# First attention of a two-layer block on 8 cores: exponentials kept in PSUM, probability parts transposed by DMA instead of by TensorE

### What does this kernel compute?

```python
q = heads(hidden_states @ Wq.T + bq)
k = heads(hidden_states @ Wk.T + bk)
v = heads(hidden_states @ Wv.T + bv)
q = apply_rope(q)
k = apply_rope(k)
scores = jnp.einsum('bhqd,bhkd->bhqk', q, k) / jnp.sqrt(jnp.asarray(HEAD_DIM, q.dtype))
scores = jnp.where(causal[None, None], scores, jnp.finfo(scores.dtype).min)
weights = jax.nn.softmax(scores, axis=-1)
context = jnp.einsum('bhqk,bhkd->bhqd', weights, v)
merged = context.transpose(0, 2, 1, 3).reshape(B, S, INNER)
return merged @ Wo.T + bo
```

### What does the change do?

In the first attention the query tiles are put together in six groups (A1, B1, C1, A2, B2, C2), each in one of three slots of PSUM (2, 2 and 1 banks). The exponentials are written in place, over the scores in PSUM. ScalarE copies the whole group out as float16 high parts and VectorE subtracts for the low parts, both not yet transposed and next to each other in SBUF. One DMA transpose for a group, issued by SP, then turns its high and low parts, 2n blocks of 128x128 float16 (72 blocks for a head). TensorE's 36 float32 transposes a head are gone, and with them the two PSUM banks that took them; a slot of scores comes free only when the low parts have been made. GpSimd now scales each later head's weights and makes their low parts, as two operations of 768 columns, where VectorE had three of 256. ScalarE makes the high parts in one operation of 768 columns instead of three. Swaps are two DMAs of 256 KB for a pair of projections instead of four of 128 KB; head 0 makes its swap on VectorE, without a DMA. The order of work on every engine is written anew. The number and shape of the matmuls are otherwise as before, and the other stages are unchanged but for how the raw weights of the next stage are loaded and quantised in pieces.

```diff
...
+    ORDER = [7, 6, 0, 1, 5, 4, 2, 3]
+    PLACE = {t: p for p, t in enumerate(ORDER)}
+    TILES = {"A1": (7,), "B1": (6, 0), "C1": (1,), "A2": (5,), "B2": (4, 2), "C2": (3,)}
+    BLOCKS = {g: sum(t + 1 for t in tiles) for g, tiles in TILES.items()}
+    BEFORE = {"A1": ("A2", 1), "A2": ("A1", 0), "B1": ("B2", 1), "B2": ("B1", 0), "C1": ("C2", 1), "C2": ("C1", 0)}
+    SLOT_BANK = {"A": 0, "B": 2, "C": 4}
+    SLOT_BLOCKS = {"A": 8, "B": 8, "C": 4}
+    FIRST_OF_HALF = {"A1": 0, "C2": 1}
+    LAST_OF_HALF = {0: "B1", 1: "B2"}
+    LAST_SCORE = "B2"
+
+    TOTAL_AT = 7
...
+    WORK = {0: [("P", 2, 1), ("O", 0, -1), ("V", 0, 1), ("O", 1, -1), ("O", 2, -1)],
+            1: [("P", 3, 1), ("O", 3, -2), ("P", 1, 2), ("P", 0, 2), ("V", 1, 1)]}
...
+        parts = {s: sb(f"parts_{s}", [P, 2 * n * P], F16) for s, n in SLOT_BLOCKS.items()}
+        pt = {g: sb(f"pt_{g}", [P, 2 * n, P], F16) for g, n in BLOCKS.items()}
...
+                def turn(u, g):
+
+                    if not exists(u):
+                        return
+                    sp.wait_ge(plo_done[g], u + 1)
+                    wait(sp, ctx_made[g], u)
+                    sp.dma_start_transpose(pt[g][:, :, :], parts[g[0]][:, 0:2 * BLOCKS[g] * P]).then_inc(turned[g], 16)
...
+                def unit(k):
+
+                    turn(k - 1, "B2")
+                    turn(k, "C1")
+                    swap(k + 1, 1)
+                    turn(k, "A1")
+                    if 0 <= k < 3:
+                        raw.load(sp, 2 * k, 2 * k + 1)
+                    turn(k, "B1")
+                    turn(k, "C2")
+                    swap(k + 2, 0)
+                    if 3 <= k + 4 < NU:
+                        load_head(sp, k + 4)
+                    turn(k, "A2")
+                    if 0 <= k < 3:
+                        raw.load(sp, 2 * k + 1, 2 * k + 2)
+                    if k == 3:
+                        raw.load(sp, 6, 7)
...
+                def cross(i):
+
+                    _, crossed_rows, times_cos, turned_rows = turning(0, i)
+                    pool.wait_ge(sin_done[i], 1)
+                    pool.wait_ge(cos_ready[i], 1)
+                    pool.tensor_tensor(turned_rows, times_cos, crossed_rows, ALU.subtract).then_inc(rope_ready[i], 1)
...
+                def weight_scale(u):
+
+                    if not 2 <= u < NU:
+                        return
+                    pool.wait_ge(w_loaded[u % 2], 16 * (u // 2 + 1))
+                    pool.tensor_scalar(w_raw[:, u % 2, :, :, :], w_raw[:, u % 2, :, :, :], W_SCALE, None, ALU.mult).then_inc(w_scaled, 1)
+
+                def weight_low(u):
+
+                    if not 2 <= u < NU:
+                        return
+                    pool.wait_ge(whi_ready, u - 1)
+                    pool.tensor_tensor(w_lo[:, u % 2, :, :, :], w_raw[:, u % 2, :, :, :], w_hi[:, u % 2, :, :, :], ALU.subtract).then_inc(wlo_ready, 1)
+
...
+                def unit(k):
+
+                    rope_turn(k + 1, 0)
+                    rope_turn(k + 1, 1)
+                    low_after(k + 1, 0)
+                    weight_low(k + 2)
+                    low_after(k + 1, 1)
+                    rope_turn(k + 1, 3)
+                    rope_turn(k + 1, 2)
+                    low_after(k + 1, 3)
+                    low_after(k + 1, 2)
+                    weight_scale(k + 3)
...
-                def turn(u, b, p):
-
-                    pe.wait_ge(exp_done, 8 * u + p + 1)
-                    for at, j0, j1 in chunks(p):
-                        wait(pe, pt_lo_done, NC * u + at - 1)
-                        for j in range(j0, j1):
-                            last = pe.transpose(c.psum[:, turned_bank(at), (j - j0) * P:(j - j0 + 1) * P],
-                                                prob[p % 2][:, (p // 2) % 2, j * P:(j + 1) * P], c.ident[:, :])
-                        last.then_inc(turned, 1)
...
+                def score(u, g):
+
+                    if not exists(u):
+                        return
+                    b = u % 2
+                    for i in (0, 2) if g[0] == "C" else range(4):
+                        pe.wait_ge(qk_ready[i], u + 1)
+                    if (u, g) == (0, "B1"):
+                        pe.wait_ge(v_ready[0], 1)
+                        pe.wait_ge(v_ready[1], 1)
+                    before, ago = BEFORE[g]
+                    wait(pe, plo_done[before], u + 1 - ago)
+                    if (u, g) == (TOTAL_AT, "C2"):
+                        pe.wait_ge(ternary.total_read, 1)
+                    if (u, g) == (TOTAL_AT, "C1"):
+                        ternary.total(pe, beside_scores)
+                    for t, at, n in columns(g):
+                        rows = slice(t * P, (t + 1) * P)
+                        for a, e in spans(at, at + n):
+                            for m, (qq, kk) in enumerate(((hi[0], hi[1]), (hi[0], lo[1]), (lo[0], hi[1]))):
+                                last = pe.matmul(slot(g)[:, a:e], qq[:, b, rows], kk[:, b, a - at:e - at], start=(m == 0), stop=(m == 2 and e < at + n))
+                        last = pe.matmul(slot(g)[:, at + n - P:at + n], c.ident_b[:, :], c.mask_qk, start=False, stop=True)
+                    last.then_inc(scored[g], 1)
+
+                def context(u, g):
+
+                    if not exists(u):
+                        return
+                    b = u % 2
+                    pe.wait_ge(turned[g], 16 * (u + 1))
+                    if g in FIRST_OF_HALF:
+                        half = FIRST_OF_HALF[g]
...
+                    n = BLOCKS[g]
+                    for t, at, _ in columns(g):
+                        p = PLACE[t]
+                        dst = c.psum[:, 5, (p % 4) * P:(p % 4 + 1) * P]
+                        for j in range(t + 1):
+                            for m, (vv, low) in enumerate(((v_hi, 0), (v_lo, 0), (v_hi, 1))):
+                                last = pe.matmul(dst, vv[:, b, j, :], pt[g][:, low * n + at // P + j, :], start=(j == 0 and m == 0), stop=(j == t and m == 2))
+                    last.then_inc(ctx_made[g], 1)
...
+                def unit(k):
+
+                    score(k, "A1")
+                    context(k - 1, "B1")
+                    proj(k + 1, 2)
+                    score(k, "B1")
+                    proj(k + 1, 3)
+                    score(k, "C2")
+                    context(k - 1, "C2")
+                    context(k - 1, "A2")
+                    out(k - 1, 0)
+                    out(k - 2, 3)
+                    context(k - 1, "B2")
+                    score(k, "A2")
+                    vals(k + 1, 0)
+                    proj(k + 2, 1)
+                    score(k, "B2")
+                    out(k - 1, 1)
+                    proj(k + 2, 0)
+                    context(k, "A1")
+                    context(k, "C1")
+                    out(k - 1, 2)
+                    vals(k + 1, 1)
...
-                def turned_hi(u, b, p):
-
-                    for at, j0, j1 in chunks(p):
-                        act.wait_ge(turned, NC * u + at + 1)
-                        if j0 == 0:
-                            wait(act, ctx_made, 8 * u + p - 3)
-                        act.activation(pt_hi[p % 2][:, (p // 2) % 2, j0 * P:j1 * P], c.psum[:, turned_bank(at), 0:(j1 - j0) * P],
-                                       ACT.Copy).then_inc(pt_hi_done, 1)
...
+                def exponent(u, g):
+
+                    if not exists(u):
+                        return
                     b = u % 2
...
+                    act.wait_ge(max_done[g], u + 1)
+                    for t, at, n in columns(g):
+                        p = PLACE[t]
+                        last = act.activation(slot(g)[:, at:at + n], slot(g)[:, at:at + n], ACT.Exp,
+                                              bias=nmax[:, b, p:p + 1], accum_out=rowsum[:, b, p:p + 1])
+                    last.then_inc(exp_done[g], 1)
+
+                def prob_hi(u, g):
+
+                    if not exists(u):
+                        return
+                    act.wait_ge(exp_done[g], u + 1)
+                    before, ago = BEFORE[g]
+                    wait(act, turned[before], 16 * (u + 1 - ago))
+                    act.activation(part(g, 0), slot(g)[:, 0:BLOCKS[g] * P], ACT.Copy).then_inc(phi_done[g], 1)
+
...
+                def cross(i):
+
+                    j, ch = PROJ[i]
+                    dve.wait_ge(proj_made[i], 1)
+                    dve.wait_ge(bias_ready, 1)
+                    half = P // 2
+                    for to, of in ((slice(0, half), slice(half, P)), (slice(half, P), slice(0, half))):
+                        last = dve.scalar_tensor_tensor(out=turning(0, i)[1][to], in0=projected(0, i)[of], scalar=head_bias[of, j, 0:1],
+                                                        in1=sin[of, ch * BANK:(ch + 1) * BANK], op0=ALU.add, op1=ALU.mult)
+                    last.then_inc(sin_done[i], 1)
...
-                def turned_lo(u, b, p):
-
```

(137 more changed lines are left out.)

730 lines of the change are left out of this document (284 added, 446 removed).

### What does the profiler show before the change?

One profiled execution on the slowest core, in us unless ns is written; L12 is line 12 of the kernel. 1 busy time (PEld: TensorE's weight loads), 2 busy tenths in 40 slices (PEclk: granted clock), 3 DMA queues, 4 the chain that ended last, 5 costly groups with the idle time before them and its releaser, 6 DMA issues. The chain is left out here.

```text
span 705.1 us, 15444 instructions; the slowest of 8 cores (695.1 to 705.1 us)
## 1 busy us (share of the span) xinstructions
PE 630.9 (89%) x5928; PEld 457.4 (65%) x5928; DVE 549.8 (78%) x1111; ACT 410.8 (58%) x888; POOL 322.4 (46%) x263
## 2 busy tenths in 40 slices
PE   6698999999999999999999999886896678499796
PEld 5456877877877877777777677674465533244395
DVE  6668888888888978988888988677868878777245
ACT  5366766766667667666666676553745325065533
POOL 1354635735735645555456356104914499400010
PEclk9889999999999999999999999999998669699989
DMA  8841221221221321321212212002200130000000
GB/s 246 213 113 25 69 68 33 69 68 31 69 68 28 73 63 22 84 53 32 68 35 65 46 29 50 1 1 65 53 1 8 54 134 2 0 1 2 1 1 16
DMA packets 25675, 36.32 MB, mean 52 GB/s; under 512 B 8129, under 2 KB 13826, under 8 KB 25602
## 3 DMA queue, kind: packets, MB, share of 16 engines
q1 hardware_dynamic: 25602, 35.33, 20.1%
HBM read 18.00 MB, written 0.26 MB: 26 GB/s over the span
## 5 line engine op out<-in xcount | busy, mean ns | idle before, releaser
L531 POOL TENSOR_TENSOR a_swp<-a_swp,a_sin 128x512 f32<-128x512 f32 x60 | 77.1, 1285 | 61.0 <-DMA a_swp<-a_lin 61.0
L982 DVE TENSOR_REDUCE a_nmax<-psum 128x1 f32<-128x1024 f32 (+7 forms) x128 | 95.6, 747 | 3.2 <-PE psum L648 3.2
L833 ACT ACTIVATE a_prob_big<-psum,a_nmax 128x1024 f32<-128x1024 f32 (+1 forms) x64 | 61.0, 953 | 61.1 <-DVE a_nmax L982 59.5
L535 POOL TENSOR_TENSOR a_rope<-a_swp,a_cosd 128x512 f32<-128x512 f32 x60 | 80.3, 1338 | 4.7
L976 DVE TENSOR_TENSOR a_pt_lo_big<-psum,a_pt_hi_big 128x512 f16<-128x512 f32 (+3 forms) x128 | 69.3, 582 | 11.7 <-ACT a_pt_hi_big L827 11.7
L675 PE MATMUL psum<-a_pt_hi_big,a_v_hi 128*128 128x128 f16 x416 | 73.0, 219 | 1.4 <-issue 1.0
L675 PE MATMUL psum<-a_pt_lo_big,a_v_hi 128*128 128x128 f16 x416 | 73.0, 219 | 0.0
L675 PE MATMUL psum<-a_pt_hi_big,a_v_lo 128*128 128x128 f16 x416 | 73.0, 219 | 0.0
L1987 ACT ACTIVATE a_prob<-psum 128x1024 f32<-128x1024 f32 (+3 forms) x64 | 39.3, 652 | 55.3 <-PE psum L1946 36.3
L647 PE MATMUL psum<-a_k_hi,a_q_hi 128*128 128x384 f16 (+1 forms) x192 | 63.2, 329 | 7.6 <-POOL a_q_lo L542 7.6
L542 POOL TENSOR_TENSOR a_q_lo<-a_rope,a_q_hi 128x512 f16<-128x512 f32 x30 | 34.8, 1160 | 71.3 <-ACT a_q_hi L802 71.3
(11 more groups left out here) (284 smaller groups left out, 1942.9 us busy)
## 6 DMA issues: line engine op xcount, KB each, us to landing
a_swp<-a_lin SPq DMA_DIRECT2D x124, 128.0 KB, 2.4
a_w_raw<-in_L_attn_Wqkv_dram SPq DMA_DIRECT2D x16, 384.0 KB, 3.8
a_wo_raw<-in_L_attn_Wo_dram SPq DMA_DIRECT2D x1, 2048.0 KB
f_raw<-in_L_ffn_w_dram SPq DMA_DIRECT2D x2, 704.0 KB, 6.7
x<-in_x_dram SPq DMA_DIRECT2D x2, 512.0 KB, 5.7
a_rope_tab<-in_rope_dram SPq DMA_DIRECT2D x2, 512.0 KB, 6.9
f_raw<-in_L_ffn_w_gate_dram SPq DMA_DIRECT2D x1, 1024.0 KB, 5.7
f_raw<-in_L_ffn_w_up_dram SPq DMA_DIRECT2D x1, 1024.0 KB, 7.8
```

The costliest lines, as they stand in the source:

```text
L531: eng.tensor_tensor(swapped_rows, swapped_rows, sin[:, ch * BANK:(ch + 1) * BANK], ALU.mult).then_inc(sin_done, 1)
L535: eng.tensor_tensor(turned_rows, swapped_rows, times_cos, ALU.add).then_inc(rope_ready, 1)
L833: act.activation(prob[p % 2][:, (p // 2) % 2, 0:BLOCKS[p] * P], scores_row(p), ACT.Exp, bias=nmax[:, b, p:p + 1], accum_out=rowsum[:, b, p ...
L982: dve.tensor_reduce(nmax[:, b, p:p + 1], scores_row(p), AX.X, ALU.max, negate=True).then_inc(max_done, 1)
```

### How long did it take before?

| what | value |
|---|---|
| time, median of 3 runs (range) | 707.79 us (705.62 to 708.6) |
| the profiled execution: its time, its span | 706.94 us, 705.1 us |
| spans of the 8 cores | 695.1 to 705.1 us |
| busy over the whole span, slowest core: PE, PEld, DVE, ACT, POOL | 630.9, 457.4, 549.8, 410.8, 322.4 us |
| moved by DMA on that core | 36.32 MB, mean 52 GB/s |

### What was expected?

PE was taken to bound the head loop, before and after: 4.0 us a head less, 63 us over 16 heads, minus 1 to 1.5 us a head for waits and some microseconds of drain, gain about 46 us: 662 us, range 640 to 725.

### Did it help?

The edit saved 10.3% of the run time.

The changed kernel takes 636.26 us (median of 4 runs, 631.18 to 671.1) against 708.09 us before: ratio 0.8968, 95% interval 0.8896 to 0.904, a gain of 72 us.

A forecast was written before the change was run, and what follows sets the result against it.

The forecast's parts named there:

- TensorE binds the loop, with no idle time: Head loop: PE has no idle time, 31.00 of 31.00 us, and still bounds after the change at about 22.5 us a head.
- The transposes take 0.11 us each, 4.0 us a head, 63 us in all, all on the path: Head loop, PE: removing 36 transposes a head saves 0.11 us each, 4.0 us a head, 63 us over 16 heads.
- 1 to 1.5 us a head for waits and some microseconds for a longer drain: Head loop and its end: loss granted against the saving, leaving a gain of about 46 us.
- slots held for five steps: Head loop, PSUM: a slot of scores is held through five steps, so less slack everywhere; part of the waits granted.
- 26.5 us a head now: Head loop before: 84 row operations adding to y in 278 us, counted as 16 for each head, make 26.5 us.
- Some microseconds for a longer drain: After the last head: the drain gets longer by some microseconds, granted as a loss.
- VectorE 20 us, GpSimd 18 us a head, transfers fit: Head loop after: DVE 22.6 to 20 us, POOL about 14 to 18 us, all transfers 16 us within 22.5 us.
- The way to the other side: DMA transposes at a third of the swaps' pace bound the loop at 37 us, near 875 us; chance of slower 0.24.
- the 10 us of the forecast: DMA engines: transposes of 2.36 MB a head take 10 us of a head at about 235 GB/s.

### Why was the prediction right in its direction and too cautious in its size?

**The main cause.** The gain of 72 us needs two things at once: TensorE no longer makes 36 float32 transposes a head, and the new structure can use the time that this sets free. With as many transposes put back into the new kernel, where no engine reads what they write, the time went from 636 to 690 us: 54 us (57 us by the ratios to before, 0.8968 and 0.977) are TensorE's own time. With the transposes taken out of the old kernel and its order kept, it took 696 to 704 us, against 707 us: the same relief was worth almost nothing there, as the period, the time from one head to the next, fell only from 26.85 to 26.51 us. What held it there were two links of waits between ScalarE, VectorE and TensorE: with both undone, the old kernel without transposes took 655 to 665 us. The remaining 16 to 18 us of the gain are what the new structure gives with the transposes' time still there (690 us, ratio 0.977).

**"TensorE binds the loop, with no idle time": right, yet only half of the truth.** It was full before, and it is full after (87.91 of 88 us). But a second limit stood 0.3 us below, which a row of a full TensorE can't show. In the old order each query tile ran to and fro between ScalarE and VectorE (high parts, low parts, the maximum of a later tile, its exponential, the next high parts), and TensorE stood in the same ring, as it had to wait until the low parts were out of a PSUM bank. These are two links. In the old kernel without transposes, the period was 26.5 us with both of them, 25.5 with the maximum taken ahead of the low parts on VectorE (688 us), 26.5 with TensorE out of the hand-over (709 us), and 24.0 with both undone (655 to 665 us): 1.05 and 0 us alone, 2.5 us together. The new kernel has neither in that form: ScalarE makes the high parts from the slot of the scores without TensorE, TensorE waits for low parts only before the next scores of a slot, and VectorE takes the maximum of the next group ahead of the low parts of an earlier one. ScalarE's waits for maxima fell from 36 to 3.3 us in 176 us. What separates 24.0 from 22.8 us was not isolated; VectorE was 92% busy there, and whether its load is the rest was not tried.

**"The transposes take 0.11 us each, 4.0 us a head, 63 us in all, all on the path": right for a head, a little high for the sum, and on the path only by way of the new order.** The early heads went from 26.85 to 22.81 us, 4.04 us each. The sum came to 54 us: between the first high part of the context and that of the third last head the transposes put back cost 50.6 us (347.84 against 297.21), in the last 2.5 heads only 5.4 us of about 10, and ahead of the first one nothing (it starts at 61.62 us without them, at 60.09 us with them).

**"1 to 1.5 us a head for waits and some microseconds for a longer drain", and nothing for what the new order brings by itself: the step that failed.** The 63 us of the transposes were cut by 17 us for fear of strict orders and of slots held for five steps, and the forecast gain was 46 us. Both terms were mis-sized. In the loop there is no such loss: the new period, 22.81 us, is that of the new kernel with the transposes put back (26.77 us) less 36 times 0.11 us, and TensorE is busy for 87.91 of 88 us. Of the 17 us, 6 to 9 were in fact missing (54 to 57 us measured against 63), ahead of the first head and in the last 2.5 heads, as just said. The larger miss is the term put at nothing: the new order brought 16 to 18 us by itself, about 6 in the late heads and 12.5 at the end, as the next two points show. Together they are the 26 us between the forecast and the result. The sum was also not what its words say: 1 to 1.5 us for each of 16 heads are 16 to 24 us, so that 17 us took the low end and left about nothing for the drain.

**"26.5 us a head now": too low.** Row operations that add to y were counted over a window of 278 us, with 16 for each head. The kernel makes one for each query tile, eight a head, and the 84 counted give 26.5 us only with eight (16 would give 53). The window also reached into the last heads, which follow each other faster. The starts of one step that each head has once in a half give 26.85 us early and 27.86 us in the six heads that also quantise, where VectorE has 2.5 us of it in one lump (0.61 and 1.91 us). After, these heads take 22.92 us, with 1.4 to 1.5 us at each of two places. That is 6 us more of gain, and the new kernel with the transposes put back has it too (26.77 us in these heads). That the smaller lumps are the reason was read from the trace and not tried. The share of TensorE's busy time, 98 to 99% there before, had hidden the loss: a matmul of 128 columns is shown as 0.22 us long where the next one starts after 0.055 us, so that short gaps are covered.

**"Some microseconds for a longer drain": the wrong sign.** From the high part of the context in the first half of the third last head to the last one it took 62.1 us before (415.65 to 477.72) and 44.2 us after (358.83 to 403.07), 17.8 us less. With the transposes put back, the new kernel took 49.6 us for this stretch (407.93 to 457.52), so 12.5 us come from its structure and 5.4 us from the transposes. TensorE was busy for 3.3 to 5.0 of each 5 us between 450 and 480 us before: with no next heads to project, it had nothing to fill the ring's waits with. That this is the reason was read from the trace and not tried.

**"VectorE 20 us, GpSimd 18 us a head, transfers fit": right.** Measured are 20.5 us for VectorE (79.18 of 88 us, times 22.81; 21.7 us in the late heads) and 18.3 us for GpSimd. The transfers fit, but with a share of 0.95 where 16 of 22.5 us, 0.71, were forecast. With half of the transposed bytes left out the time was the same, 635 us, so the DMA engines don't bind. How fast the transposes ran can only be estimated from shares. Ordinary transfers before ran at 54 GB/s for a share of 0.23, 235 GB/s if full; after, 2.36 MB a head in 22.81 us are 103 GB/s and, with the other 66 GB/s taken at 0.28, used a share of 0.67, about 155 GB/s if full. By the difference to the kernel with half of them left out (48 GB/s for a share of 0.24) it would be 200 GB/s. The Trainium skill, page "Advanced Engine Details and Errata", section "X-Bar Transpose (TRN2)", has transposes as fast as regular DMAs; by both estimates the traces show them somewhat slower.

**The way to the other side, transposes at a third of the swaps' pace, 31 us a head and 875 us in all: did not happen.** The pace was two thirds or more of the swaps', by the estimates above. (Three times the 10 us of the forecast are 30 us, which gives about 866 us.)

**How near the next limits are.** With the matmuls of the values' low parts with the high parts of the probabilities left out, 2.0 us a head, the new kernel took 627 us and gained 9 us, not 32. At 22.1 us a head VectorE was 96% busy and TensorE waited for it at the projection of the output. One more piece of work on VectorE, 1.06 us a head (the low parts of the weights, which the change had moved to GpSimd), about fitted where the clock was full: most heads took 22.9 us. How much this move gave to the gain stays open, as that kernel ran with a lower granted clock in all its runs.

### What carries over to other kernels?

A full engine hides whatever limit stands next: before counting on relief of it, follow one tile of work across the engines and add up the chain, since two links of waits can be worth 1 us and nothing alone, and 2.5 us a head together. When an order is laid anew for a lighter bottleneck, don't discount the gain by habit; ask whether every wait now lands on work made well ahead. Measure the period of a loop between starts of one step that occurs once in each turn, early and late in the loop, and look at the last turns by themselves.

### What did the runs show of the hardware?

- DMA transposes of float16 within SBUF move in small packets. The kernel after has about 9,200 more packets of under 512 B a head, 128 for each 128x128 block, so 256 bytes each, and the engines are busier for a byte with them (155 to 200 GB/s if full, against 235 for the swaps and weights, estimated from shares). Landings took 3.1 us (group C) to 6.1 us (group A) at the median:

```profile
a_pt_C<-a_parts_C SPq DMA_TRANSPOSE x32, 3.1
a_pt_A<-a_parts_A SPq DMA_TRANSPOSE x32, 6.1
a_pt_B<-a_parts_B SPq DMA_TRANSPOSE x32, 4.6
```

- The share of the DMA engines can go above 1 in a profile (1.11 between 60 and 82 us after), and 0.95 was no proof that they bind: with half of the transposed bytes left out it fell to 0.71, and a head took 22.81 us as before.

```profile
60.00:82.00 22.00, 22.00 (x243) 16.47 (x242) 19.29 (x32) 18.55 (x35) 18.58 (x15) 1.00 1.11 196
```

- The same subtraction of 128x768 (float32 less float16, to float16) took 1.65 us on GpSimd in the changed kernel, and 1.06 us on VectorE where it was moved back there (medians of 14):

```profile
L637 POOL TENSOR_TENSOR a_w_lo<-a_w_raw,a_w_hi x14: 1644/1647/1650, 45.1 to 342.3; 128x768 f16<-128x768 f32 x14
...
L1102 DVE TENSOR_TENSOR a_w_lo<-a_w_raw,a_w_hi x14: 945/1066/1887, 47.6 to 369.5; 128x768 f16<-128x768 f32 x14
```
